# Gate and up products of a mixture-of-experts block: three rounded products each, or one fp32 matmul

**Profile.** How to read it: one execution, slowest core, us unless ns; L and a number is a source line. 1 busy time by engine, 2 the same in 40 slices (tenths; PEclk the granted TensorE clock), 3 DMA queues, 4 the chain that set the end, 5 groups by cost and what they waited for, 6 DMA issues and landing times.

```text
span 1402.6 us, 37646 instructions
## 1 busy us (share of the span) xinstructions
PE 1173.7 (84%) x14724; PEld 763.1 (54%) x14724; DVE 762.2 (54%) x1559; ACT 741.5 (53%) x1296; POOL 396.7 (28%) x428
## 2 busy tenths in 40 slices
PE   2547977899698986989879896889979898799868
PEld 1325744576455754567445673557645575456635
DVE  7793297432973358623785229742496335860044
ACT  1474674276644665356652667427663466536522
POOL 5681182012610155001630028101361015400000
PEclk9997999999899999999989999999989999899979
DMA  4620240021300232002410125002220023200000
GB/s 159 117 61 10 67 98 23 18 65 36 81 9 18 67 55 66 2 19 67 72 49 2 36 63 89 19 18 67 47 75 2 18 67 57 64 2 11 10 1 8
DMA packets 73629, 63.66 MB, mean 45 GB/s; under 512 B 23792, under 2 KB 71920, under 8 KB 72304
## 3 DMA queue, kind: packets, MB, share of 16 engines
q1 hardware_dynamic: 73456, 61.17, 18.5%
HBM read 42.14 MB, written 19.01 MB: 44 GB/s over the span
## 4 chain that ended last, share of the span: by engine, by line
PE 54%; DVE 20%; issue 18%; POOL 4%; ACT 3%; DVEq 0%; DMA 0%; POOLq 0%; ACTq 0%; SPq 0%
PE ps L999 10%; PE ps L992 9%; PE ps L1014 8%; PE ps L1059 7%; PE ps L1047 4%; DVE copied L725 4%; PE ps L1048 4%; PE ps L1049 4%; POOL rel_op L429 3%; DVE col_max L735 3%; PE ps L915 2%; PE ps L1118 2%; POOL content_op L425 2%; PE ps L959 2%; PE ps L928 1%
## 5 line engine op out<-in xcount | busy, mean ns | idle before, releaser
L509 ACT ACTIVATE probs<-ps 128x512 f32<-128x512 f32 x512 | 293.9, 597 | 172.1 <-PE ps L999 141.7
L499 ACT CAST copied<-ps 128x512 bf16<-128x512 f32 x512 | 264.1, 604 | 138.4 <-PE ps L959 69.5
L425 POOL TENSOR_TENSOR content_op<-q_pc,ownb 128x512 bf16<-128x512 bf16 x128 | 139.0, 1086 | 391.7 <-PE ps L959 185.9
L999 PE MATMUL ps<-qrel,rel 128*128 128x32 bf16 x5120 | 211.3, 194 | 0.2
L557 ACT ACTIVATE probs<-ps 128x512 f32<-128x512 f32 x136 | 81.2, 597 | 244.2 <-PE ps L1049 244.1
L429 POOL TENSOR_TENSOR rel_op<-lead,ownb 128x256 bf16<-128x256 bf16 x256 | 204.3, 817 | 0.0
L999 PEld LDWEIGHTS ps<-qrel,rel 128*128 128x128 bf16 x5120 | 182.1, 102 | 0.6 <-issue 0.4
L992 PE MATMUL ps<-qst,kst 128*128 128x64 bf16 x2560 | 135.0, 198 | 36.9 <-issue 20.5
L831 DVE TENSOR_TENSOR probs<-ps,probs 128x512 f32<-128x512 f32 x136 | 93.8, 690 | 124.4 <-PE ps L1049 124.4
L1014 PE MATMUL ps<-probs,v_ones 128*32 128x256 f32 x2048 | 158.6, 390 | 2.7 <-ACT probs L509 1.7
L992 PEld LDWEIGHTS ps<-qst,kst 128*128 128x128 bf16 x2560 | 102.5, 101 | 96.6 <-issue 88.7
(11 more groups left out here) (170 smaller groups left out, 1647.4 us busy)
## 6 DMA issues: line engine op xcount, KB each, us to landing
qst<-q_pieces SPq DMA_DIRECT2D x96, 64.0 KB
qrel<-q_pieces SPq DMA_DIRECT2D x16, 384.0 KB
qrel<-q_pieces SPq DMA_DIRECT2D x16, 256.0 KB
q_pieces<-q_pc SPq DMA_DIRECT2D x8, 384.0 KB, 3.7
k_pieces<-k_pc SPq DMA_DIRECT2D x8, 384.0 KB, 4.6
q_pieces<-q_even SPq DMA_DIRECT2D x8, 384.0 KB, 3.7
q_pieces<-q_odd SPq DMA_DIRECT2D x8, 384.0 KB, 4.4
k_pieces<-far_pc SPq DMA_DIRECT2D x8, 384.0 KB, 5.5
```

The source lines that it names most:

```text
L425: pool.tensor_tensor(content_op[:, g % 2, :].rearrange("p (h q) -> p h q", q=QG), q_pc[:, 0, QG * g:QG * (g + 1)].unsqueeze(1).broadcast_t ...
L499: act.copy(copied[:, g % NCOPY, kb, :], bank[(KB * g + kb) % NT]).then_inc(scores_copied, 1)
L509: act.activation(probs[:, u % 2, :, q0:q0 + QG], bank[n % NT].rearrange("p (h q) -> p h q", q=QG), ACT.Exp, scale=SCORE_SCALE).then_inc(ex ...
L999: last = pe.matmul(by_query[:, :, j:j + 2], rel[:, t0:t0 + P], qrel[:, :, q0:q0 + 2], start=False, stop=(j == QG - 2), skip_group_check=True)
```

**Old kernel.**

| what | value |
|---|---|
| time, median of 3 runs | 1404.13 us (1399.85 to 1404.66) |
| span of the profiled execution | 1402.6 us |
| TensorE busy | 1173.7 us (84%) |
| VectorE busy | 762.2 us (54%) |
| ScalarE busy | 741.5 us (53%) |
| GpSimd busy | 396.7 us (28%) |
| gate and up matmuls, L1047 to L1049 | 816 records, 372.8 us busy |
| down matmuls, L1059 | 272 records for 136 matmuls, 137.8 us busy |
| chain that ended last | PE 54%, DVE 20%, issue 18%, POOL 4%, ACT 3% |

**Computes.**

```python
h = _layernorm(x) * (1 + cb) + sb                       # [tokens, 128], fp32
logits = h @ gate_w.T                                   # routing, gives combine [tokens, 32]
...
g = silu(einsum('th,eih->tei', h, w_gate))
u = einsum('th,eih->tei', h, w_up)
routed = einsum('tei,ehi->th', g * u * combine[:, :, None], w_down)
shared = (silu(h @ sh_gate.T) * (h @ sh_up.T)) @ sh_down.T
return routed + shared
```

**Change tried.** Each gate or up product becomes one matmul on the fp32 weights and the fp32 activations. The weights are loaded straight into their own tiles. The copies that ScalarE (rounded) and GpSimd (remainder) made of the weights at the start go, and so do the two VectorE copies per sequence of the activations. The first gate product waits for the activations (`h2_t_done`) and no longer for their split.

```diff
-        wg_hi, wg_lo, wu_hi, wu_lo = (
-            sb(n, [P, BLK + 1, P], F32R) for n in ("wg_hi", "wg_lo", "wu_hi", "wu_lo"))
-        wd = sb("wd", [P, BLK + 1, P])
+        wg, wu, wd = (sb(n, [P, BLK + 1, P]) for n in ("wg", "wu", "wd"))
...
-            pool.wait_ge(experts_hi, 1)
-            pool.tensor_tensor(wg_lo[:], wg32, wg_hi[:], ALU.subtract).then_inc(consts_ready, 1)
-            pool.wait_ge(experts_hi, 2)
-            pool.tensor_tensor(wu_lo[:], wu32, wu_hi[:], ALU.subtract).then_inc(consts_ready, 1)
...
-            act.wait_ge(experts_in, 16 * len(expert_loads))
-            act.copy(wg_hi[:], wg32).then_inc(experts_hi, 1)
-            act.copy(wu_hi[:], wu32).then_inc(experts_hi, 1)
...
-                    if h == DVE_AT["split"]:
-                        dve.wait_ge(h2_t_done, b + 1)
-                        link(dve.tensor_copy(h2_hi[:], h2_t))
-                        dve.tensor_tensor(h2_lo[:], h2_t, h2_hi[:], ALU.subtract).then_inc(h2_split, 1)
...
-                def two_part_product(dst, w_hi, w_lo):
-
-                    pe.matmul(dst, w_lo, h2_hi[:], start=True, stop=False)
-                    pe.matmul(dst, w_hi, h2_lo[:], start=False, stop=False)
-                    return pe.matmul(dst, w_hi, h2_hi[:], start=False, stop=True)
...
-                            pe.wait_ge(h2_split, b + 1)
-                        two_part_product(bank[4], wg_hi[:, n, :], wg_lo[:, n, :]).then_inc(gate_mm, 1)
+                            pe.wait_ge(h2_t_done, b + 1)
+                        pe.matmul(bank[4], wg[:, n, :], h2_t, start=True, stop=True).then_inc(gate_mm, 1)
                         if n >= 1:
                             pe.wait_ge(gated_done, (BLK + 1) * b + n)
-                        two_part_product(bank[5], wu_hi[:, n, :], wu_lo[:, n, :]).then_inc(up_mm, 1)
+                        pe.matmul(bank[5], wu[:, n, :], h2_t, start=True, stop=True).then_inc(up_mm, 1)
...
-            pe.wait_ge(consts_ready, 4)
+            pe.wait_ge(consts_ready, 2)
```

More of the change, by code:

```diff
@@ L36 @@
 BF16 = mybir.dt.bfloat16
-F32R = mybir.dt.float32r
 ALU = mybir.AluOpType
@@ L67 @@
 ONE = 1
-PREP_LINKS, OUT_LINKS = 18, 27
+PREP_LINKS, OUT_LINKS = 18, 26
 def near(kb, g):
@@ L158, in build @@
         combine_t = spare[0:3 * E, 15 * S:15 * S + S // 2].bitcast(BF16)
-        h2_hi, h2_lo = sb("h2_hi", [P, S], F32R), sb("h2_lo", [P, S], F32R)
         mod_post = sb("mod_post", [P, 5])
@@ L190, in build @@
         rel_piece = wmod[:, 0:TW // 2].bitcast(BF16)
-        wg32, wu32 = (spare[:, 3 * TW + n * (BLK + 1) * P:3 * TW + (n + 1) * (BLK + 1) * P].rearrange(
-            "p (n i) -> p n i", i=P) for n in range(2))
         ps = ctx.enter_context(nc.psum_tensor("ps", [P, 8, 512], F32))
@@ L201, in build @@
         lead_dram = nc.dram_tensor("q_lead_rows", [H, D, 2 * NG], BF16, kind="Internal").ap()
-        mod_in, experts_hi = sem("mod_in"), sem("experts_hi")
+        mod_in = sem("mod_in")
         first_in, tables_in, experts_in = sem("first_in"), sem("tables_in"), sem("experts_in")
@@ L234, in build @@
                              "residual_done"))
-        var2_done, rstd2_done, h2_done, h2_turned, h2_t_done, h2_split = (
-            sem(n) for n in ("var2_done", "rstd2_done", "h2_done", "h2_turned", "h2_t_done", "h2_split"))
+        var2_done, rstd2_done, h2_done, h2_turned, h2_t_done = (
+            sem(n) for n in ("var2_done", "rstd2_done", "h2_done", "h2_turned", "h2_t_done"))
         logits_done, sigmoid_done, combine_done, combine_turned, combine_t_done = (
@@ L262, in build @@
         ]
-        expert_loads = [(wg32, a["wg"]), (wu32, a["wu"]), (wd[:], a["wd"])]
+        expert_loads = [(wg[:], a["wg"]), (wu[:], a["wu"]), (wd[:], a["wd"])]
         N_STORES = 5
@@ L275, in build @@
         ACT_AT = dict(comb=6, attn=8, h2=15, route=18, weights=26)
-        DVE_AT = dict(comb=4, hand=8, residual=10, norm=13, split=17, rank=19, choose=19, weigh=23)
+        DVE_AT = dict(comb=4, hand=8, residual=10, norm=13, rank=19, choose=19, weigh=23)
         GATES, WEIGHTS = 9, 12
```

**Predicted.** The prediction took TensorE to set the pace where the change acts: 1404 + 40 (late slots) + 6 (slots 9 to 11) - 7 (VectorE copies) - 2 (weight copies) = 1441 us; it predicted 1440 us, range 1427 to 1451.

**Outcome.** Change in run time: +1.3%.

| what | before | after |
|---|---|---|
| median, runs of the same chip | 1402.03 us | 1419.47 us |
| span of the profiled execution | 1402.6 us | 1418.0 us |
| TensorE busy | 1173.7 us | 1199.4 us |
| VectorE busy | 762.2 us | 749.1 us |
| time / time before | | 1.013 (95% interval 1.0106 to 1.0154) |

What follows compares the result with a forecast made beforehand.

Steps and rivals of the forecast that it cites:

- The main cause of the slowdown: Late slots: TensorE sets the pace; one fp32 product costs 0.87 us against 0.69 us for the three rounded ones it replaces.
- The products were put at 46 us: Gate and up products, slots 9 to 25: 40 us in slots 12 to 25 plus 6 us in slots 9 to 11.
- Late slots, 40 us forecast: Slots 12 to 25, held by TensorE: 14 slots in each of 8 sequences, 112 x 0.36 = 40 us more.
- the 0.36 us: Each late slot: two longer products add 2 x 0.18 = 0.36 us.
- doubled but partly hidden: Slots 9 to 11, shared with VectorE's routing chain, partly at half clock: 0.7 us extra per sequence, 6 us.
- run beside longer work that TensorE waits for anyway: Kernel start: weight copies run beside longer work TensorE waits for anyway, so removing them gives 2 us back.
- The split was put at 7 us: Two VectorE activation copies stand on the chain with 0.90 us; removing them in eight sequences gives back about 7 us.

**Why the direction was right and the size wrong.**

**The main cause of the slowdown held.** The fp32 product occupies TensorE for longer than three fp32r products, and TensorE sets the pace of the late slots. (A slot holds the gate and the up product of one of the 17 expert blocks of a sequence; there are 8 sequences. The first blocks have slots 9 to 11; the late slots, 12 to 25, also hold the spread of the routing weights and the fp32 down product.) With the products alone changed and all copies left in place the kernel took 1432.6 us against 1403.7 us: 28.9 us is what they cost, more than the 17.4 us of the whole change. Start to start one fp32 matmul of 512 columns takes 0.86 us, one fp32r 0.23 us, one bf16 (the spread) 0.22 us. The Trainium skill says on its page "FP8 and Floating Point Precision", section "TensorE Precision Notes", that a true fp32 matmul takes four passes through the array; the trace agrees, with 0.86 / 0.22 = 3.9. A late slot went from 2.49 to 2.79 us.

**The products were put at 46 us, and they cost 29.** This is the main error, and two terms made it.

- Late slots, 40 us forecast, 29.6 us between the traces. The forecast took two products in each of 14 late slots in 8 sequences, 112 x 0.36 us. The step that failed is the 0.36 us. It is twice the difference of 0.87 us for an fp32 matmul (a third of 2.62 us for three in a row at the end of the kernel) and 0.69 us for three fp32r ones. The slot shows 0.30 us: in the slot the fp32 matmul takes 0.86 us, and the fp32r one slightly more than 0.23 us (six of them are 2.49 - 0.86 - 0.22 = 1.41 us). A small rounding in each becomes a sixth of the difference. Only 13 of the 14 slots lie in the stretch that lost 29.6 us, and 13 x 8 x 0.30 = 31 us; slot 12 belongs to the next point.
- Slots 9 to 11, 6 us forecast for a cost "doubled but partly hidden". With the products alone changed, slots 9 to 12 together took 166.0 us in eight sequences against 166.9 us: no loss. The step that failed is that TensorE's clock was taken as it was before. Part of the cost is hidden behind VectorE's routing chain; the rest was, by what the rows show, paid back by the clock. The chain of waits of the kernel before, sequence 1, slot 10 and then slot 12 (start us, us on the chain):

```profile
382.29 0.53 PE ps L1047
...
383.25 0.43 PE ps L1049
383.67 0.43 PE ps L1047
...
384.53 0.44 PE ps L1049
...
392.59 0.34 PE ps L1047
...
393.78 0.43 PE ps L1047
394.21 0.43 PE ps L1048
394.63 0.44 PE ps L1049
```

and of the kernel after, the same slots:

```profile
376.45 1.82 PE ps L1085 x2
378.27 1.66 PE ps L1088 x2
...
387.36 0.91 PE ps L1085 x2
388.27 0.87 PE ps L1088 x2
```

In slot 10 TensorE has just stood idle for 4 to 5 us and runs at 1.2 GHz in both kernels (granted clock 0.50 before, 0.57 after): the pair of products grew from 2.7 us (382.29 to 384.97) to 1.82 + 1.66 = 3.5 us. In slot 12 the kernel before is at 1.2 GHz again (0.43 us a matmul, granted clock 0.50), the kernel after at 2.4 GHz (1.00): its pair takes 1.8 us, where the six rounded ones take 2.5 us (392.59 to 395.07). The 0.8 us lost in one is nearly won in the other. The forecast took the half clock as given and let it only double the cost.

Other sequences agree. In sequences 1 to 5 slot 12 was at 1.2 GHz in the kernel before, and with the products alone changed slots 9 to 12 became 0.1 to 1.0 us shorter. In sequences 0 and 6 slot 12 was at 2.4 GHz already, so that nothing could be won there: the stretch became 1.1 and 1.0 us longer. That is the forecast's 0.7 us for slots 9 to 11 and 0.36 us for slot 12 almost exactly, so in these two sequences, where the clock did not help, the cost was sized well. With the products of the first three blocks rounded again the kernel got slower, 1430.0 us against 1424.1 us, and slot 12 fell back to 1.2 GHz in six of the eight sequences. No run changed the clock alone, so that it paid for these slots is read, not proved.

**The weight copies at the start were put at 2 us, and were worth 6.5 us.** The step "run beside longer work that TensorE waits for anyway" was wrong because that longer work was itself held up. TensorE waits for a table that VectorE cuts, and two of VectorE's instructions took 3.6 and 4.9 us while GpSimd subtracted, 0.7 and 0.5 us without it. With the copies put back into the changed kernel it took 1426.0 us instead of 1419.5 us; with GpSimd's two made to wait for the table it took 1419.1 us, as without any. The Trainium skill, page "SBUF — State Buffer", section "Who interferes with whom", has the rule: casts and tensor_scalar operations of VectorE can enter a mode in which they share a port pair with GpSimd, and whoever comes second is fully blocked. The trace of the kernel before agrees: the cast ends at 101.81 us, GpSimd's first copy at 101.26 us, and the next pair at 106.71 and 106.43 us.

**The split was put at 7 us and was worth 4.6 us.** The split is the pair of VectorE copies (rounded and remainder) of the activations, 0.9 us per sequence. That it lay on the path was right: put back alone, the kernel took 1424.1 us instead of 1419.5 us. Not all of its 0.9 us per sequence came back. What took the rest was not isolated.

**The sum.** Forecast 40 + 6 - 7 - 2 = +37 us. Measured, each alone: +28.9 - 4.6 - 6.5 = +17.8 us, against 17.4 us for the whole. The close agreement is partly luck, since the median of the kernel before differed by 1.7 us between the two sets of runs that this sum mixes: taken directly, the changed kernel is 13.1 us below the one with the products alone changed, where 4.6 + 6.5 = 11.1 us. So the parts add up to within 2 us. Of the miss of about 20 us some 17 us lie in the price of the products, 4.5 us in the weight copies, and 2.4 us the other way in the split. The range, 1427 to 1451 us, left 14 us below the sum of 1441 us, less than the error in the products alone.

**What to carry to other kernels.**

Price a matmul by the distance between starts in a stretch where TensorE never waits, and take both sides of a comparison from a whole slot: a difference of two small numbers, times a hundred, is where a forecast fails. Before work beside the critical path is called free, look whether it stretches the instructions on it: here a GpSimd operation that had begun before a VectorE cast cost as much as if it stood in front of it. Do not take the clock of the kernel before for that of the kernel after: where TensorE has pauses, a change of its work can move the clock in the next slots. And an fp32 matmul is not cheaper than three fp32r ones because it is one instruction.

**What the runs showed of the hardware that was not expected.**

- fp32r at 512 columns runs at nearly the pace of bf16: 0.23 us and 0.22 us from start to start. So a product in three rounded parts (1.41 / 2 = 0.70 us) beats the fp32 one (0.86 us) on TensorE.
- VectorE beside GpSimd: a 128x1024 cast to bf16 of 0.68 us took 3.62 us, and a tensor_scalar of 0.49 us took 4.87 us, while GpSimd ran subtractions of 4.8 and 5.2 us on SBUF. The held-back copies restored 0.68 and 0.48 us.
- More TensorE work in a stretch with pauses went with less time: slots 9 to 12 took 20.9 us on the mean with all products in fp32 (167.2 / 8, granted clock mostly 0.84 or 0.92) and 21.8 us with three blocks rounded (174.2 / 8, mostly 0.78). The one full-length sequence in which slot 12 kept the full clock with three blocks rounded was 0.5 us faster and not slower.
